# One-by-one register loads, fewer waits, another order of steps, and later gathers in the two expert layers of a four-layer model

## The diff under test

In both expert layers the number of the expert, and in the second that of the tile, is loaded right where its step uses it, one register at a time; the padded tables go. Waits that another wait or the program's order implies are left out. TensorE and ScalarE take `hidden` and its activation ahead of the next `turn` and its copy (before: behind). GpSimd of the second layer issues 40 gathers and from then on one gather and one scatter in turn. The last 16 tiles are normalised in groups of 4, 4, 4, 2, 2 (before: 8, 4, 2, 2), and the normalising starts one unit sooner (KEEP_AFTER 4 for 5).

```diff
 # route (expert layer 1)
-        def experts_of(engine, s):
+        def expert_of(engine, s):
             return nc.values_load_multi_w_load_instructions(
-                ex.table[0:1, s:s + LOADED], [engine], ...)[1]
+                ex.table[0:1, s:s + 1], [engine], ...)[1][0]
...
             for s in range(STEPS):
-                if s % LOADED == 0:
-                    experts = experts_of(mybir.EngineType.PE, s)
+                if s + 2 < STEPS:
+                    hidden(s + 2)
                 if s + 3 < STEPS:
                     turn(s + 3)
-                if s + 2 < STEPS:
-                    hidden(s + 2)
-                output(s, experts[s % LOADED])
+                output(s)          # loads its expert first
...
             def rows_transposed(s):
                 act.wait_ge(turned, s + 1)
-                if s >= DEEP:
-                    act.wait_ge(hid_made, s - DEEP + 1)
...
             def activate(s):
                 act.wait_ge(hid_made, s + 1)
-                if s >= DEEP:
-                    act.wait_ge(y_made, s - DEEP + 1)
...
             for s in range(STEPS):
+                if s + 2 < STEPS:
+                    activate(s + 2)
                 if s + 3 < STEPS:
                     rows_transposed(s + 3)
-                if s + 2 < STEPS:
-                    activate(s + 2)
 # route_pairs (expert layer 2)
-    PORTION, KEEP_AFTER = 8, 5
-    ends = list(range(8, NT - 8 + 1, 8)) + [NT - 4, NT - 2, NT]
+    PORTION, KEEP_AFTER, LEAD = 8, 4, 40
+    ends = list(range(8, NT - 16 + 1, 8)) + [NT - 12, NT - 8, NT - 4, NT - 2, NT]
...
-            for t in range(NT):
-                gather(t)
-            for t in range(NT):
-                scatter(t)
+            for t in range(NT + LEAD):
+                if t < NT:
+                    gather(t)
+                if t >= LEAD:
+                    scatter(t - LEAD)
...
-            def hidden(u, tile):
-                pe.wait_ge(rows_ready, needed(u) + 1)
-                wait_past(pe, hid_ready, u - 2)
+            def hidden(u):
+                tile = tile_of(mybir.EngineType.PE, u)
+                if u == 0 or needed(u) > needed(u - 1):
+                    pe.wait_ge(rows_ready, needed(u) + 1)
                 pe.wait_ge(w1_in[u % RING], 16 * (u // RING + 1))
...
-            def output(u, expert):
+            def output(u):
+                expert = expert_of(mybir.EngineType.PE, u)
...
-            def add_output(u, tile):
+            def add_output(u):
+                tile = tile_of(mybir.EngineType.DVE, u)
```

More of the change, by code:

```diff
@@ L763 @@
 GRP = 4
-GROUPS, TAKEN, LOADED = 2, 8, 4
+GROUPS, TAKEN = 2, 8
 SCORED, EARLY = 6, 20
@@ L773 @@
 FETCHED, HELD = 16, 8
-UNITS_LOADED = 8
 def edges_of_walk():
@@ L835, in prepare_choice @@
         self.group_steps = (TOPK * TOK // GROUPS + self.n * (P - 1)) // P
-        self.table_len = -(-GROUPS * self.group_steps // LOADED) * LOADED
         self.slots, self.gates = choice.slots, choice.gates
@@ L841, in prepare_choice @@
         self.token_no, self.high, self.low = (sb(x, [P, NT * TOPK]) for x in ("token_no", "high", "low"))
-        self.table = sb("table", [1, self.table_len], I32)
+        self.table = sb("table", [1, GROUPS * self.group_steps], I32)
 class Pairs:
@@ L851, in __init__ @@
         self.take = sb("take", [P, NT], I32)
-        padded = -(-UNITS // UNITS_LOADED) * UNITS_LOADED
-        self.experts, self.tiles = sb("experts", [1, padded], I32), sb("tiles", [1, padded], I32)
+        self.experts, self.tiles = sb("experts", [1, UNITS], I32), sb("tiles", [1, UNITS], I32)
         self.until, self.unit_no = sb("until", [P, NEDGE]), sb("unit_no", [P, UNITS])
@@ L1373, in _ @@
             nc.vector.tensor_copy(ex.taken[:, 0, :], token_bank[:, 0:S])
-            nc.vector.memset(ex.table[:, GROUPS * ex.group_steps:], 0)
-            nc.vector.tensor_copy(ex.table[:, 0:GROUPS * ex.group_steps], expert[:, :, :].rearrange("p g s -> p (g s)"))
+            nc.vector.tensor_copy(ex.table[:, :], expert[:, :, :].rearrange("p g s -> p (g s)"))
 def route(nc, c, ex, shared):
@@ L1408, in route @@
         block = ctx.enter_context(nc.Block())
-        def experts_of(engine, s):
+        def expert_of(engine, s):
             return nc.values_load_multi_w_load_instructions(
-                ex.table[0:1, s:s + LOADED], [engine], min_val=0, max_val=ex.n - 1,
-                skip_runtime_bounds_check_because="the choice counts the experts passed and takes the minimum with the last one")[1]
+                ex.table[0:1, s:s + 1], [engine], min_val=0, max_val=ex.n - 1,
+                skip_runtime_bounds_check_because="the choice counts the experts passed and takes the minimum with the last one")[1][0]
         @block.gpsimd
@@ L1429, in _ @@
             for s in range(STEPS):
-                if s % LOADED == 0:
-                    experts = experts_of(mybir.EngineType.SP, s)
+                expert = expert_of(mybir.EngineType.SP, s)
                 if s >= RING:
                     sp.wait_ge(hid_made, s - RING + 1)
-                sp.dma_start(w1_now[s % RING][:, :], flat(ex.w1[:, bass.ds(experts[s % LOADED], 1), :])).then_inc(w1_in[s % RING], 16)
+                sp.dma_start(w1_now[s % RING][:, :], flat(ex.w1[:, bass.ds(expert, 1), :])).then_inc(w1_in[s % RING], 16)
             for r in range(RING):
@@ L1443, in turn @@
                 pe.wait_ge(taken[s % TAKEN], 16 * (s // TAKEN + 1))
-                wait_past(pe, rows_ready, s - TURNS + 1)
+                if 0 < s < 3:
+                    pe.wait_ge(rows_ready, s)
                 nc.tensor.transpose(turn_bank[s % TURNS][:, 0:P], rows_sb[:, s % TAKEN, :], c.ident[:, :]
@@ L1456, in hidden, with output @@
                 mm.then_inc(hid_made, 1)
-            def output(s, e):
+            def output(s):
+                e = expert_of(mybir.EngineType.PE, s)
                 pe.wait_ge(hid_ready, s + 1)
@@ L1476, in _ @@
             for s in range(STEPS):
-                if s % LOADED == 0:
-                    experts = experts_of(mybir.EngineType.PE, s)
+                if s + 2 < STEPS:
+                    hidden(s + 2)
                 if s + 3 < STEPS:
                     turn(s + 3)
-                if s + 2 < STEPS:
-                    hidden(s + 2)
-                output(s, experts[s % LOADED])
+                output(s)
                 if s < LISTED:
@@ L1825, in _ @@
             nc.vector.tensor_scalar(at_place[:, :], place_no[:, :], tile_no[:, 0:1], None, ALU.is_equal).then_inc(vector_did, 1)
-            nc.vector.memset(pairs.tiles[:, UNITS:], 0)
-            nc.vector.memset(pairs.experts[:, UNITS:], 0)
-            nc.vector.tensor_copy(pairs.tiles[:, 0:UNITS], tile_of[0:1, :])
+            nc.vector.tensor_copy(pairs.tiles[:, :], tile_of[0:1, :])
             dve.wait_ge(inverted, PARTS)
@@ L1835, in _ @@
             dve.wait_ge(tabled, 1)
-            nc.vector.tensor_copy(pairs.experts[:, 0:UNITS], table_bank[0:1, UNITS:2 * UNITS])
+            nc.vector.tensor_copy(pairs.experts[:, :], table_bank[0:1, UNITS:2 * UNITS])
 def route_pairs(nc, c, ex, pairs, out):
-    S, RING, DEEP, AHEAD, LOAD = UNITS, 12, 4, 2, UNITS_LOADED
-    PORTION, KEEP_AFTER = 8, 5
-    ends = list(range(8, NT - 8 + 1, 8)) + [NT - 4, NT - 2, NT]
+    S, RING, DEEP, AHEAD = UNITS, 12, 4, 2
+    PORTION, KEEP_AFTER, LEAD = 8, 4, 40
+    ends = list(range(8, NT - 16 + 1, 8)) + [NT - 12, NT - 8, NT - 4, NT - 2, NT]
     starts = [0] + ends[:-1]
@@ L1867, in route_pairs, with expert_of, tile_of @@
         block = ctx.enter_context(nc.Block())
-        def experts_of(engine, u):
+        def expert_of(engine, u):
             return nc.values_load_multi_w_load_instructions(
-                pairs.experts[0:1, u:u + LOAD], [engine], min_val=0, max_val=ex.n - 1,
-                skip_runtime_bounds_check_because="a sum of one-hot places times the experts of the walk")[1]
-        def tiles_of(engine, u):
+                pairs.experts[0:1, u:u + 1], [engine], min_val=0, max_val=ex.n - 1,
+                skip_runtime_bounds_check_because="a sum of one-hot places times the experts of the walk")[1][0]
+        def tile_of(engine, u):
             return nc.values_load_multi_w_load_instructions(
-                pairs.tiles[0:1, u:u + LOAD], [engine], min_val=0, max_val=NT - 1,
-                skip_runtime_bounds_check_because="a count of tiles passed, of which the choice takes the minimum with the last one")[1]
+                pairs.tiles[0:1, u:u + 1], [engine], min_val=0, max_val=NT - 1,
+                skip_runtime_bounds_check_because="a count of tiles passed, of which the choice takes the minimum with the last one")[1][0]
         def gathered(engine, t):
@@ L1907, in _ @@
             for u in range(S):
-                if u % LOAD == 0:
-                    experts = experts_of(mybir.EngineType.SP, u)
+                expert = expert_of(mybir.EngineType.SP, u)
                 wait_past(sp, hid_ready, u - RING + 1)
```

(27 more changed lines are left out.)

## The computation

```python
x = _layernorm(x + _L0_attn_ref(x, ...))
x = _layernorm(x + _L0_ffn_ref(x, ...))     # expert layer 1: 14 experts, top 2, silu, two shared experts
x = _layernorm(x + _L1_attn_ref(x, ...))
x = _layernorm(x + _L1_ffn_ref(x, ...))     # attention, then expert layer 2: 8 experts, top 2, gelu
...
# expert layer 1, per routed expert:  _ffn(xf) = silu(rms_norm(xf) @ W1) @ W2, weighted by its gate
# expert layer 2:
hmid = gelu(einsum('th,ehf->tef', hn2, w1))
y = einsum('tef,efh->th', hmid * gates[:, :, None], w2)
return x1 + y
```

## The kernel as it stood

| | before |
|---|---|
| median of 3 executions | 2212.17 us (2210.95 to 2212.8) |
| the profiled execution's own time | 2218.36 us |
| its span in the trace | 2216.5 us |
| mean granted TensorE clock | 0.92 |
| busy share of the span: TensorE, VectorE, ScalarE, GpSimd | 80%, 64%, 60%, 47% |
| expert layer 1, first to last result copy (L1544) | 942.1 to 1202.1 us |
| expert layer 2, first to last matmul into `duo_y_bank` (L1934) | 1900.9 to 2196.0 us |

### Its profile

How to read it: one execution, slowest core, us unless ns; L and a number is a source line. 1 busy time by engine, 2 the same in 40 slices (tenths; PEclk the granted TensorE clock), 3 DMA queues, 4 the chain that set the end, 5 groups by cost and what they waited for, 6 DMA issues and landing times. The chain is left out here.

```text
span 2216.5 us, 51460 instructions
## 1 busy us (share of the span) xinstructions
PE 1782.7 (80%) x15928; PEld 1439.8 (65%) x15928; DVE 1412.7 (64%) x5778; ACT 1331.0 (60%) x3320; POOL 1051.8 (47%) x1384
## 2 busy tenths in 40 slices
PE   7799999999999988788886688885899984238774
PEld 6555555555555577688775477775699972128774
DVE  2478887887888756634212699995788957116664
ACT  3588888888888734133443488885798951015442
POOL 2133333333333232245554788874598981641234
PEclk9899999999999989899998799998999985559897
DMA  7899999999999640144555122222212226433331
GB/s 227 272 306 311 311 314 314 312 306 309 316 315 306 211 134 20 41 138 142 155 154 136 31 55 60 61 53 47 72 35 54 53 39 94 131 91 119 106 114 52
DMA packets 222087, 350.07 MB, mean 158 GB/s; under 512 B 56928, under 2 KB 169568, under 8 KB 221312
## 3 DMA queue, kind: packets, MB, share of 16 engines
q1 hardware_dynamic: 187024, 305.34, 44.1%
q0 software_dynamic: 14144, 31.16, 5.7%
q10 hardware_dynamic: 20656, 10.29, 1.6%
HBM read 160.82 MB, written 144.67 MB: 138 GB/s over the span
## 5 line engine op out<-in xcount | busy, mean ns | idle before, releaser
L183 POOL TENSOR_SCALAR_AFFINE_SELECT heads_raw_relative<-heads_raw_relative 128x508 f32<-128x508 f32 x256 | 166.6, 675 | 498.4 <-ACT heads_raw_relative L568 458.1
L568 ACT COPY heads_raw_relative<-heads_rel_bank 128x768 f32<-128x768 f32 x247 | 198.9, 805 | 121.7 <-PE heads_rel_bank L463 121.5
L492 PE MATMUL attend_turn_bank<-ident,attend_score 128*128 128x128 f32 x1536 | 230.9, 286 | 21.1 <-ACT attend_prob_t L574 20.6
L492 PEld LDWEIGHTS attend_turn_bank<-ident,attend_score 128*128 128x128 f32 x1536 | 163.3, 141 | 117.2 <-ACT attend_prob_t L574 68.7
L574 ACT ACTIVATE attend_prob_t<-attend_turn_bank 128x384 f32<-128x384 f32 x512 | 225.2, 501 | 6.2 <-PE attend_turn_bank L492 6.2
L578 ACT ACTIVATE attend_score<-attend_score,attend_extreme 128x128 f32<-128x128 f32 x512 | 215.6, 421 | 9.0 <-DVE attend_extreme L625 8.7
L625 DVE CUSTOM_DVE_ANT_0 attend_score<-attend_score_bank,heads_relative 128x256 f32<-128x256 f32 x512 | 215.0, 420 | 0.0
L1423 POOL DMA_INDIRECT moe_route_rows_sb<-tokens,moe_taken x154 | 145.9, 947 | 123.5 <-PE moe_route_bank L1445 76.3
L1934 PE MATMUL duo_y_bank<-moe_w,duo_hid 128*128 x632 | 112.1, 305 | 111.7 <-issue 62.3
L631 DVE TENSOR_SCALAR attend_score<-attend_score,attend_extreme 128x256 f32<-128x256 f32 x512 | 196.1, 383 | 0.0
L622 DVE CUSTOM_DVE_ANT_0 attend_score<-attend_score_bank,heads_relative 128x128 f32<-128x128 f32 x512 | 146.6, 286 | 73.7 <-PE attend_score_bank L463 49.0
(11 more groups left out here) (438 smaller groups left out, 5283.4 us busy)
## 6 DMA issues: line engine op xcount, KB each, us to landing
shear<-heads_raw_relative SPq DMA_DIRECT2D x128, 768.0 KB, 6.2
heads_relative<-shear SPq DMA_DIRECT2D x128, 768.0 KB, 5.6
duo_w_now<-moe_w SPq DMA_DIRECT2D x158, 129.0 KB
moe_route_w_now<-moe_w SPq DMA_DIRECT2D x154, 129.0 KB
expert_out<-moe_route_y ACTq DMA_DIRECT2D x38, 256.0 KB
qk_heads<-heads_qk_out SPq DMA_DIRECT2D x32, 256.0 KB, 4.0
heads_qk<-qk_heads SPq DMA_DIRECT2D x128, 64.0 KB
pair_rows<-groups SPq DMA_DIRECT2D x16, 260.0 KB, 9.3
```

The lines of the kernel that those rows point to most:

```text
L183: m = nc.gpsimd.affine_select(out=future, in_=future, compare_op=ALU.is_ge, fill=-BIG, base=1 - P, pattern=[[0, QUAD], [1, P - 1]], channe ...
L492: mm = nc.tensor.transpose(bank[:, j * P:(j + 1) * P], score[:, (h - LAG) % RING, j * P:(j + 1) * P], c.ident[:, :])
L568: nc.scalar.copy(raw[:, ring, 2 * half:2 * half + 2, :], r_bank[:, :, 0:W]).then_inc(rel_moved, 1)
```

## Measured

The edit cost 0.82% of the run time.

The changed kernel is slower: 2229.99 us against 2212.49 us, medians of 10 runs each; the ratio is 1.0082, 95% interval 1.0064 to 1.0100, which is some 18 us.

A forecast was written before the change was run, and what follows sets the result against it. It took two stages to decide: layer 2's opening flood of GpSimd gathers and layer 1's new loop. -30 + 2 + 9 + 10 - 6 = -15 us gave 2197 us, range 2165 to 2226; chance of slower 0.26.

The forecast's parts named there:

- Loads one by one are as many as before: Both expert layers: single loads, no more than before, spread where TensorE has queued work; with waits left out, -6 us.
- Several waits go: Both expert layers: some waits are left out; no size of its own, counted with the loads in one estimate of -6 us.
- The flood in which GpSimd issues gathers back to back: Start of layer 2: stops at 40 gathers instead of 64, 24 x 1.24 = 30 us sooner, so -30 us.
- units that have to be done later: Layer 2: one or two units that crept through during the removed part of the flood come later, +2 us.
- A third of the flood's time comes back: Layer 2: the 24 moved gathers run between scatters and cost a third of the flood's 30 us, +9 us.
- the forecast's three terms: Layer 2, moved gathers: -30 us for the shorter flood, +2 for units done later, +9 for gathers between scatters.
- the strongest way to slower: Moved gathers cost as much between scatters as in the flood, layer 1's loop 20 us or more: about 2228 us.
- Layer 1's new loop of matmul, activation and copy: Layer 1: 1.30 us a round against 1.00; 66 steps could lose 20 us, half of it counted, +10 us.

## Review

### Why the prediction was wrong

The forecast was 2197 us, faster; the kernel took 2230 us. **The main cause is the loads on TensorE: loaded one by one, each load delays the matmuls behind it.** With TensorE's loads alone put back into groups, the changed kernel took 1.0018 times the time before instead of 1.0082, some 14 of the 18 us; and with the loads one by one as the only change, the kernel before became slower by 1.92%, some 41 us.

Point by point:

- *"Loads one by one are as many as before, but spread where TensorE has queued work, and several waits go: -6 us, an estimate."* This step failed, and the term is about +14 us with the waits left out. As many registers are loaded as before, but a group of four or eight is one load instruction, and one by one they are four or eight. By the program's loops that makes 782 more loads on all engines. The page of the profile counts 51,460 instructions before and 52,208 with single loads as the only change: 782 more, less 3 that filled the padded tables and 31 matmul records missing from the second trace.

  In layer 2 TensorE now executes two loads in each of 158 units, before two in each eight. In stretches of 20 us in which GpSimd is idle and the clock is at full speed, a unit took 1.04 to 1.08 us before, 1.44 to 1.62 us with single loads as the only change, 1.32 to 1.33 us in the changed kernel, and 1.63 to 1.67 us when one more load per unit was added to that; with TensorE's loads in groups it is 1.10 to 1.16 us. A unit's matmuls, 0.45 us for W1 and as much for W2 from start to start, do not hide them. The forecast gave no row for its claim that queued work would.

  The Trainium skill (Runtime: NRT & Kernel Launch, section Instruction fetch mechanics) gives about 200 ns for each loaded register, even in bulk; the page speaks of loads from HBM. For the extra load, which reads SBUF, the trace shows 0.30 us with its address, the same order of size; it differs on the group: by a price per register, eight in one load would cost as much as eight loads, and the kernel with TensorE's loads in groups has units about 0.2 us closer together. Whether single loads issued a unit ahead of their use would cost as much was not tried.
- *Several waits go.* They matter, and the forecast had them in one lump with the loads. With the implied waits put back into the changed kernel a unit took 1.42 to 1.53 us instead of 1.33, and the one run took 2245 us. The left-out waits thus gave back part of what the loads took. That is one part of why the whole change (1.0082) is cheaper than its loads alone (1.0192); the moved gathers, 6 us, are another, and the rest was not taken apart. With the loads in groups, all of the change but the loads measured 0.9992 (0.9970 to 1.0015), so there the waits bring little that shows.
- *The flood in which GpSimd issues gathers back to back, at the start of layer 2, ends 24 gathers sooner: -30 us, +2 us for units that have to be done later.* Right in mechanism and size: with the change units ran steadily 47 us after the stage's first W2 matmul, before 81.
- *A third of the flood's time comes back, because the 24 gathers then run between the scatters: +9 us.* Mis-sized: some 22 us came back. With the moved gathers and the smaller last groups as the only change the kernel was 0.28% faster (0.08% to 0.48%), 6 us, where the forecast's three terms give 19. In three stretches of 20 us in which gathers and scatters alternate back to back, TensorE completed 49, 30 and 31 records, where 164 are usual. By this net a gather costs nearly as much between the scatters as in the flood. The forecast named this as the strongest way to slower and gave it too little weight. Its figure for that way, 2228 us, lies next to the measured 2230 by luck: it had a loop of 20 us or more in layer 1 and the loads and waits still at -6.
- *Layer 1's new loop of matmul, activation and copy: 1.30 us a round, +10 us.* The loop is there, at 1.36 us in the round read from the trace, and layer 1 took 264.1 us instead of 260.0. Four traces with the new order and no added waits show 263.7 to 264.5 us, with loads in groups or one by one, and two with the old order and grouped loads 258.0 and 260.0 us. So the loop costs 4 to 6 us, half of the forecast. In the old order the single loads alone take layer 1 to 264.2 us; in the new order they add nothing to that.

Of the 33 us by which the forecast missed, the loads make some 20 and the gathers some 13, while the loop takes some 5 off. The 5 that are left are not explained; the loads of VectorE and SyncE may be part of them.

The time from unit to unit grew by 0.25 us, which over 158 units would be 40 us, and the kernel lost 18. The stretches in which the transfers hold everything up take part of the stage, and there a unit's own length counts for little; how much of the difference this is was not measured.

### What to carry to other kernels

A register load on an engine that feeds the critical path is an instruction like any other in its order: price it by adding one more and reading how far apart the units of work come to lie, not by idle time. Here TensorE counts as busy for 19.71 of 20 us with single loads and 18.79 before, while it completes 128 matmul records instead of 158. Keep run-time indices loaded several at a time on the busiest engine. Moving transfers out of a flood helps only if they cost less in the new place, so look first at what the same kind of transfer does there in the trace of the kernel before.

### What the runs showed of the hardware that was not expected

- One register load on TensorE, with the address made from it, lengthened a unit by 0.30 us although TensorE had 0.9 us of matmuls a unit.
- Waits that never hold are not free when the engine's own order of instructions sets the pace: 0.1 to 0.2 us a unit here, in one run, for about two such waits a unit on TensorE and one on ScalarE.
- While GpSimd issues indirect transfers of 128 rows back to back, an engine that waits for a finished matmul starts 6 to 22 us after it, though in the stretches of 20 us read from such times the DMA engines are busy only 28% to 49%; when the flood of gathers stops, it is over within 7 to 12 us. It shows in the flood and, shorter, in the bursts of gathers and scatters. Which path is held up was not tested.
